# Routing weights of a mixture of experts: turned on VectorE instead of TensorE, and a router tiled over column groups

### Which function is being tuned?

```python
h = _layernorm(x) * (1 + ca) + sa
x = x + ga * attention(h, Wq, Wk, Wv)
h = _layernorm(x) * (1 + cb) + sb           # "norm2", then h2 in the kernel
# feed-forward, flat = h as (tokens, 128):
router_probs = softmax(flat @ router_w + router_b)
topk_probs, topk_idx = top_k(router_probs, 2)
weights = zeros.at[token, topk_idx].add(topk_probs)
shared_out = gelu(flat @ sw1 + sb1) @ sw2 + sb2
h1 = gelu(einsum('td,edh->teh', flat, rw1) + rb1)
expert_out = einsum('teh,ehd->ted', h1, rw2) + rb2
mixed = einsum('ted,te->td', expert_out, weights)
x = x + gb * (shared_out + mixed)
```

### What does the change do?

The router's product is turned round: `router_w`, padded from 8 to 32 columns, is the stationary operand, and each tile of 128 tokens writes its own 32 partitions of the bank. VectorE transposes the logits in blocks of 32x32, and later the weights in the same way; TensorE's `w_transposes`, ScalarE's `weight_rows` and VectorE's `weights_t` are gone. The tables of the routing move from a PSUM bank to SBUF. Whole weights, high and low parts are stored to DRAM in three transfers; the eight broadcasts are issued first, then three loads bring the split form for `expert_bias`, which moves from chunk 3 to chunk 12 of its batch. The second norm and the low part of h2 of batches 2 and 3 move from VectorE to GpSimd. The transposes of batch 3's norm move from step 26 to step 8, the routers of batches 2 and 3 from steps 14 and 31 to 5 and 13, and the routing within the feed-forward layer takes two instructions per step for every batch. The core of the diff:

```diff
     KW = 64 + E
-    WHOLE = 96
+    G = 32
+    WHOLE, HI, LO = range(3)
     PLAIN = 2
-    H2_LATE = ((B - 2, 0), (B - 1, 26))
-    LOGITS_LATE = ((B - 2, 14), (B - 1, 31))
+    H2_LATE = ((B - 2, 0), (B - 1, 8))
+    LOGITS_LATE = ((B - 2, 5), (B - 1, 13))
     VALUES_AT = {(1, 0): 0, (3, 0): 1, (HB * 2, HT - 1): 2, (U - 2, 0): 3}
-    ROUTE_ATTENTION = (6, 6, 6)
-    ROUTE_PASSAGE = (2, 4)
+    ROUTE_ATTENTION = (6, 6, 7)
+    ROUTE_PASSAGE = 10
     WEIGHTS_LO = ((), (), (0,), (1,), (2,), (3, 4), (5, 6), ())
-    NORM2_LAST = 20
-    H2_LO_LATE = ((B - 2, 19), (B - 1, 35))
     AHEAD = 4
     ROUTE_STEPS = 18
-    ROUTE_AT = (0, 3, 2)
-    WT_AT = (12, 12, 11)
+    ROUTE_FROM = {2: 1, 20: 2, 34: 3}
+    BIAS_AT = 12
...
-        wst = sb("wst", [P, T, WHOLE + E])
-        flat_wst = wst[:].rearrange("p t n -> p (t n)")
+        lgt = sb("lgt", [P, T, G])
+        wst = sb("wst", [P, 3, T, G])
+        flat_wst = wst[:].rearrange("p k t g -> p (k t g)")
+        wst_t = sb("wst_t", [P, 3, P])
-        wt_rows = sb("wt_rows", [WHOLE + E, 2, S])
...
-        wt_dram = nc.dram_tensor("wt_dram", [B, E, S], F32).ap()
+        wt_dram = nc.dram_tensor("wt_dram", [B, 3, G, S], F32).ap()
...
-        def in_q_bank(n, width, count):
-            o = (B + n) * T * E
-            t = q_ps[:, o:o + count * width]
+        def table(n, width, count):
+            t = late_sb[:, n * T * E:n * T * E + count * width]
...
-        pr = in_q_bank(0, E, T)
-        pr_left = in_q_bank(1, E, T)
-        is_top = in_q_bank(2, E, T)
-        chosen = (chosen_first, in_q_bank(3, E, T))
-        wt = in_q_bank(4, E, T)
-        er = in_q_bank(5, T, 1)[:, 0]
-        lmax = in_q_bank(6, T, B)
+        logits_ps = q_ps[:, 0:T * G].rearrange("p (t g) -> p t g", t=T)
+        pr = table(0, E, T)
+        pr_left = table(1, E, T)
+        is_top = table(2, E, T)
+        chosen = (chosen_first, table(3, E, T))
+        wt = table(4, E, T)
+        er = table(5, T, 1)[:, 0]
+        lmax = table(6, T, B)
...
+            def load_split(b):
+                sp.wait_ge(wt_t_zeroed, 1)
+                sp.wait_ge(wt_split_stored, 32 * (b + 1))
+                if b >= 2:
+                    sp.wait_ge(accumulated, (b - 1) * NK)
+                for q, kind in ((0, HI), (32, LO), (64, HI)):
+                    sp.dma_start(full(wt_t[q:q + E, b % 2]), wt_dram[b, kind, 0:E]).then_inc(wt_t_in[b % 2], 16)
...
-                sp.wait_ge(wt_rows_ready, b + 1)
-                sp.dma_start(wt_dram[b], wt_rows[WHOLE:WHOLE + E, b % 2]).then_inc(wt_stored, 16)
+                sp.wait_ge(wst_turned, b + 1)
+                sp.dma_start(wt_dram[b, WHOLE].rearrange("g (t n) -> t g n", t=T), wst_t[:, WHOLE]).then_inc(wt_stored, 16)
+                for kind in (HI, LO):
+                    sp.dma_start(wt_dram[b, kind].rearrange("g (t n) -> t g n", t=T), wst_t[:, kind]).then_inc(wt_split_stored, 16)
...
-                    sp.dma_start(wb[b % 2][:, e - 1], wt_dram[b, e - 1:e].to_broadcast([P, S])).then_inc(wb_in[e], 16)
+                    sp.dma_start(wb[b % 2][:, e - 1], wt_dram[b, WHOLE, e - 1:e].to_broadcast([P, S])).then_inc(wb_in[e], 16)
+                load_split(b)
...
+            pool.memset(full(wt_t[:]), 0.0).then_inc(wt_t_zeroed, 1)
...
-            rsqrt_var(1, 2, var_eps2_ready, rstd2_ready)
-            rsqrt_var(1, B - 1, var_eps2_ready, rstd2_ready)
-            for b in range(2, B):
-                router_exp(b)
+            norm2(2)
+            h2_split_lo(2)
+            norm2(B - 1)
+            router_exp(2)
+            h2_split_lo(B - 1)
+            router_exp(B - 1)
...
-            def weight_rows(b):
-                act.wait_ge(wst_transposed, b + 1)
-                if b >= 2:
-                    act.wait_ge(wt_stored, 16 * (b - 1))
-                act.activation(wt_rows[WHOLE:, b % 2], a_ps[WHOLE:WHOLE + E, :], ACT.Copy).then_inc(wt_rows_ready, 1)
...
-            def norm2(b, t):
-                if t == 0:
-                    dve.wait_ge(rstd2_ready, b + 1)
-                    dve.wait_ge(n2_transposed, b)
-                i = dve.tensor_scalar(n2_sb[:, t], x1_sb[:, b, t], mv[:, 1, b, t, 0:1], rstd[:, 1, b, t:t + 1], ALU.subtract, ALU.mult)
-                if t == T - 1:
-                    i.then_inc(n2_ready, 1)
-            def h2_split_lo(b):
-                dve.wait_ge(h2_hi_ready, b + 1)
-                dve.tensor_tensor(h2_lo[:, b], h2[:, b % 2], full(h2_hi[:, b]), ALU.subtract).then_inc(h2_lo_ready, 1)
             def router_logits(b):
...
                     dve.wait_ge(small_in, 64)
-                dve.tensor_tensor(lg[:, b], q_ps[:, b * T * E:(b + 1) * T * E].rearrange("p (t e) -> p t e", t=T),
-                                  rb_sb[:, None, :].to_broadcast([P, T, E]), ALU.add).then_inc(logits_ready, 1)
+                dve.transpose(lgt[:].rearrange("p t g -> p (t g)"), q_ps[:, 0:T * G]).then_inc(logits_turned, 1)
+                dve.wait_ge(logits_turned, b + 1)
+                dve.tensor_tensor(lg[:, b], lgt[:, :, 0:E], rb_sb[:, None, :].to_broadcast([P, T, E]), ALU.add).then_inc(logits_ready, 1)
                 dve.wait_ge(logits_ready, b + 1)
...
                 if b:
-                    dve.wait_ge(wst_transposed, b)
-                step(dve.tensor_copy, wst[:, :, 0:E].bitcast(F32R), wt)
+                    dve.wait_ge(wst_turned, b)
+                step(dve.tensor_copy, wst[:, HI, :, 0:E].bitcast(F32R), wt)
                 yield
-                dve.tensor_copy(wst[:, :, 64:64 + E].bitcast(F32R), wt)
-                step(dve.tensor_copy, wst[:, :, WHOLE:WHOLE + E], wt)
+                step(dve.tensor_copy, wst[:, WHOLE, :, 0:E], wt)
                 assert count[0] == ROUTE_STEPS * (b + 1)
-                dve.tensor_tensor(wst[:, :, 32:32 + E].bitcast(F32R), wt, wst[:, :, 0:E], ALU.subtract).then_inc(wst_ready, 1)
+                dve.tensor_tensor(wst[:, LO, :, 0:E].bitcast(F32R), wt, wst[:, HI, :, 0:E], ALU.subtract).then_inc(wst_ready, 1)
                 yield
-            def weights_t(b):
-                dve.wait_ge(wt_rows_ready, b + 1)
-                if b >= 2:
-                    dve.wait_ge(accumulated, (b - 1) * NK)
-                dve.tensor_copy(wt_t[:, b % 2], a_ps[0:KW, :]).then_inc(wt_t_ready, 1)
+                dve.wait_ge(route_steps_done, count[0])
+                dve.wait_ge(wst_ready, b + 1)
+                if b:
+                    dve.wait_ge(wt_stored, 16 * b)
+                    dve.wait_ge(wt_split_stored, 32 * b)
+                dve.transpose(wst_t[:].rearrange("p k n -> p (k n)"), wst[:].rearrange("p k t g -> p (k t g)")).then_inc(wst_turned, 1)
+                yield
...
-                        route_on(ROUTE_ATTENTION[2])
+                        route_on(ROUTE_ATTENTION[1])
...
-                    route_on(ROUTE_PASSAGE[0])
-                    for t in range(T):
-                        norm2(2, t)
-                    route_on(ROUTE_PASSAGE[1])
+                    route_on(ROUTE_PASSAGE)
...
                     weigh(K + 1)
-                if b + 1 < B:
-                    if b and k == ROUTE_AT[b]:
-                        route = router_steps(b + 1)
-                    if b == 0 or k >= ROUTE_AT[b]:
-                        next(route, None)
+                if ROUTE_FROM.get(K, 1) > 1:
+                    route = router_steps(ROUTE_FROM[K])
+                if K >= min(ROUTE_FROM):
+                    next(route, None)
                 if K > 1:
                 for late, when in LOGITS_LATE:
-                    if K == when + 1:
+                    if K == when + 2:
                         router_logits(late)
-                if b + 1 < B:
-                    if b and k >= ROUTE_AT[b]:
-                        next(route, None)
-                    if k == WT_AT[b] + 3:
-                        weights_t(b + 1)
-                if NORM2_LAST <= K < NORM2_LAST + T:
-                    norm2(B - 1, K - NORM2_LAST)
-                for late, when in H2_LO_LATE:
-                    if K == when:
-                        h2_split_lo(late)
+                if K >= min(ROUTE_FROM):
+                    next(route, None)
                 if b and k == 6:
...
                 else:
-                    pe.wait_ge(wst_ready, b)
+                    pe.wait_ge(logits_turned, b)
                 for t in range(T):
-                    i = pe.matmul(q_ps[:, (b * T + t) * E:(b * T + t + 1) * E], h2[:, b % 2, t * P:(t + 1) * P], router_w, start=True, stop=True)
+                    i = pe.matmul(q_ps[t * G:(t + 1) * G, 0:T * G], router_w, h2[:, b % 2, t * P:(t + 1) * P], start=True, stop=True)
                 i.then_inc(router_mm, 1)
-            def w_transposes(b):
-                pe.wait_ge(wst_ready, b + 1)
-                pe.wait_ge(h2_ready, min(b + 2, B))
-                if b:
-                    pe.wait_ge(wt_t_ready, b)
-                if b >= 2:
-                    pe.wait_ge(out_ready, b - 1)
```

(37 more changed lines are left out.)

### What did one profiled run look like?

How to read it: one execution, slowest core, us unless ns; L and a number is a source line. 1 busy time by engine, 2 the same in 40 slices (tenths; PEclk the granted TensorE clock), 3 DMA queues, 4 the chain that set the end, 5 groups by cost and what they waited for, 6 DMA issues and landing times.

```text
span 167.1 us, 3025 instructions
## 1 busy us (share of the span) xinstructions
PE 160.8 (96%) x834; PEld 129.9 (78%) x834; DVE 141.6 (85%) x394; ACT 132.6 (79%) x247; POOL 48.2 (29%) x59
## 2 busy tenths in 40 slices
PE   7699999999999999999999999999999999999992
PEld 5466778989999878888888787888888888888860
DVE  2888957977997999997799989899999898989842
ACT  3347977898799799988597789889888889888842
POOL 3347066839996030000690000291000000000000
PEclk9999999999999999999999999999999999999999
DMA  4991000000000970000680100085010086010001
GB/s 110 374 426 57 4 0 0 2 4 0 0 0 11 248 255 0 0 0 10 212 287 4 56 6 0 31 268 211 2 65 0 20 273 217 0 65 4 0 0 63
DMA packets 7184, 13.72 MB, mean 82 GB/s; under 512 B 1096, under 2 KB 2016, under 8 KB 6912
## 3 DMA queue, kind: packets, MB, share of 16 engines
q1 hardware_dynamic: 7024, 13.53, 24.2%
q10 hardware_dynamic: 144, 0.00, 0.0%
HBM read 12.42 MB, written 1.11 MB: 81 GB/s over the span
## 4 chain that ended last, share of the span: by engine, by line
PE 90%; DVE 3%; DMA 2%; POOL 2%; ACT 1%; issue 1%; SPq 0%; ACTq 0%
PE bank L970 22%; PE bank L972 22%; PE bank L971 22%; PE bank L1064 9%; PE bank L1038 4%; PE bank L1026 3%; DMA early_sb<-early 2%; PE bank L1091 2%; PE bank L1050 2%; PE bank L1102 1%; PE bank L1080 1%; PE bank L1205 1%; DVE nmax L670 1%; DVE n_sb L644 1%; PE bank L1003 1%
## 5 line engine op out<-in xcount | busy, mean ns | idle before, releaser
L577 ACT ACTIVATE p_sb<-bank,late_sb 128x512 f32<-128x512 f32 x72 | 49.3, 685 | 6.3 <-PE bank L972 5.3
L589 ACT ACTIVATE t_hi<-pt_sb 128x512 fp32r<-128x512 f32 x64 | 40.3, 630 | 6.8 <-DVE pt_sb L906 6.1
L914 DVE TENSOR_TENSOR t_lo<-pt_sb,t_hi 128x512 fp32r<-128x512 f32 x64 | 43.8, 684 | 1.5 <-ACT t_hi L589 1.3
L970 PE MATMUL bank<-t_hi,w_hi 128*128 128x512 f32 x72 | 29.4, 408 | 0.2
L970 PE MATMUL bank<-h_hi,w_hi 128*128 128x512 f32 x72 | 28.9, 402 | 0.0
L972 PE MATMUL bank<-h_hi,w_lo 128*128 128x512 f32 x72 | 28.5, 396 | 0.0
L971 PE MATMUL bank<-t_lo,w_hi 128*128 128x512 f32 x72 | 28.5, 396 | 0.0
L971 PE MATMUL bank<-h_lo,w_hi 128*128 128x512 f32 x72 | 28.5, 396 | 0.0
L972 PE MATMUL bank<-t_hi,w_lo 128*128 128x512 f32 x72 | 28.5, 395 | 0.0
L408 POOL TENSOR_TENSOR ex<-euler,le 128x32 f32<-128x32 f32 x2 | 12.8, 6418 | 39.6 <-DVE le L716 39.6
L906 DVE TENSOR_TENSOR pt_sb<-p_sb,wb_even 128x512 f32<-128x512 f32 x32 | 21.9, 684 | 1.7 <-ACT p_sb L577 1.7
(11 more groups left out here) (132 smaller groups left out, 243.6 us busy)
## 6 DMA issues: line engine op xcount, KB each, us to landing
wb_even<-wt_dram SPq DMA_DIRECT2D x16, 256.0 KB, 5.0
w_sb<-wt_dram SPq DMA_DIRECT2D x16, 256.0 KB, 5.1
w_sb<-w SPq DMA_DIRECT2D x2, 1152.0 KB, 8.2
x_sb<-x SPq DMA_DIRECT2D x3, 256.0 KB, 4.3
out<-x_sb SPq DMA_DIRECT2D x3, 256.0 KB, 2.0
early_sb<-early SPq DMA_DIRECT2D x2, 192.0 KB, 3.8
x_sb<-x SPq DMA_DIRECT2D x2, 128.0 KB, 2.3
out<-x_sb SPq DMA_DIRECT2D x2, 128.0 KB, 1.7
```

What stands on the lines that cost most here:

```text
L577: act.activation(act_sb[:, K % SL], hid_ps[K % AHEAD][:], ACT.Gelu, bias=b1[:, k // HC, k % HC:k % HC + 1]).then_inc(gelu_ready, 1)
L589: act.activation(t_hi[:, K % SL], src[:, K % SL], ACT.Copy).then_inc(t_hi_ready, 1)
L914: dve.tensor_tensor(t_lo[:, K % SL], src[:, K % SL], full(t_hi[:, K % SL]), ALU.subtract).then_inc(t_lo_ready, 1)
L970: pe.matmul(ps, lhs[0], rhs[0], start=start, stop=False)
```

### How long did it take before?

| what | value |
|---|---|
| time, median of 3 runs | 170.21 us (170.01 to 170.56) |
| time of the profiled execution | 168.91 us |
| its span | 167.1 us |
| TensorE (PE), matmuls | busy 160.8 us, 96% |
| TensorE, weight loads (PEld) | busy 129.9 us, 78% |
| VectorE (DVE) | busy 141.6 us, 85% |
| ScalarE (ACT) | busy 132.6 us, 79% |
| GpSimd (POOL) | busy 48.2 us, 29% |
| chain of work that ended last | PE 90%, DVE 3%, DMA 2%, POOL 2% |
| granted TensorE clock | 1.00 of full |

### What was predicted before the run?

The prediction took TensorE to set the time; 1.8 us from weight transposes and 0.8 us from routers summed to 2.6 us less, giving 167.7 us, 8 in 10 between 166.0 and 169.9 us.

### Faster or slower?

Change in run time: +3.2%.

| | before | after |
|---|---|---|
| time, median | 170.11 us (169.45 to 170.56, 4 runs) | 175.44 us (174.77 to 176.24, 4 runs) |
| ratio, 95% interval | | 1.032 (1.026 to 1.037) |
| time of the profiled execution | 168.91 us | 175.37 us |

The change makes the kernel slower by 5.3 us. These lines are from the page of the kernel after: the span, the busy times, the chain that ended last, and from the costliest groups the first matmul of each `accumulate` with the idle time ahead of it.

A forecast was written before the change was run, and what follows sets the result against it.

The forecast's parts named there:

- TensorE is the limit, so what leaves its queue is won: Whole kernel: TensorE, busy 96% of the span, sets the time; only TensorE time taken out counts, unless a new wait returns it.
- The size of the TensorE term: TensorE's queue: weight transposes out, 1.8 us in all; four routers 0.2 us less each on average, 0.8 us; sum 2.6 us.
- Neither is the limit, and this should only soften small stalls: VectorE loses weight copies, two norms, two low parts, gains short block transposes; ScalarE loses four copies; no size given.
- GpSimd has room for two norms and two low parts: GpSimd had idled 6.14 us before batch 3's power; batch 2's norm ends near 55.6 us, before its transposes at 57.98 us.
- The strongest way to slower: At the passage, batch 0's broadcasts or batch 2's norm come late, TensorE stands 3 to 4 us: 171.3 us; slower 0.11.

### Why was the prediction wrong?

The prediction was 167.7 us, a gain of 2.5 us; the time is 175.44 us, a loss of 5.3 us. It took TensorE for the only limit and summed what leaves its queue.

- **TensorE is the limit, so what leaves its queue is won.** True behind step 13 of the 72 feed-forward steps: there TensorE hardly pauses in either kernel, and two sets of weight transposes, 0.44 us each, are won. (The same steps took 84.31 us before and 80.75 us after, but 2.2 us of this are two routers and a norm's transposes that moved ahead of step 13.) It does not hold after the change for the last units of attention and the first 13 steps. In the kernel before both engines were nearly always busy in the last 17.70 us ahead of step 13, TensorE for 17.57 and VectorE for 17.00 us, so VectorE had little to spare; after the change it sets the pace there (23.87 of 24.70 us, TensorE 20.96). A wait of 0.7 and one of 0.5 us for the exponentials appeared in the last units of attention, where TensorE had had transposes and longer routers to do.
- **The size of the TensorE term.** The transposes of the weights were put at 1.8 us in all, 0.45 us a set, and the trace before has 0.44. The routers were put at 0.8 us less. From the start of a router to that of the matmul behind it the time went from 0.81 to 0.35 us: its eight matmuls on four column groups cost 0.04 us each, far under the 0.12 us of full-width matmuls with the same 128 columns. With the slower matmuls on both sides a router went from 0.89 to 0.54 us, 0.35 us less (0.34 for the one of batch 0 within attention), or 1.4 us over four. So the whole term is about 3.2 us, an estimate from these rows, and was put too low at 2.6 us.
- **"Neither is the limit, and this should only soften small stalls", said of VectorE and ScalarE. This is the step that failed.** It counted the instructions that VectorE loses and gains and took their durations as fixed. The durations changed. With the routing tables in SBUF instead of PSUM, the small two-input instructions read both inputs from SBUF, and each waited for the GpSimd pass that was under way: twelve of them took 6.0 us too much. With the tables put back in PSUM and nothing else undone, the kernel took 171.38 us.
- **GpSimd has room for two norms and two low parts.** It has the time, but its passes are not free for VectorE. Two low-part subtractions of VectorE took 1.43 and 1.79 us instead of 0.685, each beside a GpSimd pass over SBUF. One table instruction in the first steps took 1.03 us, and an instruction of four columns on the statistics 0.78 us instead of 0.17. Batch 2's norm ended at 60.05 us and not at the forecast 55.6, since its statistics come from the VectorE that had fallen behind.
- **The strongest way to slower** was seen at the right place, the passage from attention to the feed-forward layer, with the wrong mechanism and size: it named broadcasts or a norm that come late and 171.3 us. At step 2 VectorE went from its own work to the first weighing without idle time, so the broadcasts did not hold it.

The main cause of the 5.3 us is that the routing tables were moved to SBUF while GpSimd was given more passes over SBUF: undoing both gives 4.7 us back (170.73 us; 4.3 us by the ratios to the kernel before on the same chip), undoing the tables alone 4.1 us, undoing GpSimd's parts alone 3.8 us. In the kernel before, moving the tables alone cost 2.2 us (171.89 us, against 169.73). The other part is order: with both undone, doing the routing of batch 1 at the old pace (six instructions at the passage and one per step, not ten and two) gave another 1.7 us and ended at 169.05 us, level with the kernel before. Why that kernel, with 3.2 us less TensorE work by the estimate above, is level and not ahead is only partly shown. In its trace are 1.6 us of waits for exponentials and a low part that the kernel before does not have. Its profiled execution also ran slower at the start, ahead of the first router: sixteen context matmuls of attention that start at 31.32 us in the kernel before start at 33.02 us in it, and from there to the end it took 135.0 us against 135.8. How much of such a start its median holds was not separated, and the rest is open.

The Trainium skill has the mechanism on the page SBUF — State Buffer, section "SBUF: two separate sides": VectorE and GpSimd share a pair of ports under an exclusive lock, which a VectorE operation needs if it has two SBUF inputs and GpSimd reads SBUF, and the loser blocks until the other's instruction ends. The traces agree: the held table instructions end within 0.1 us of the GpSimd pass, and those with one input in PSUM stay at 0.2 us.

### What carries over to other kernels?

Before small VectorE tables are moved from PSUM to SBUF, look for GpSimd passes in the same stretch: an instruction of 0.2 us with two SBUF inputs can come to last as long as what is left of a GpSimd pass, here up to 1.07 us. Work that is given to an idle GpSimd can lengthen VectorE's instructions without adding one, so count it where VectorE sets the pace. And judge the limit by stretch: TensorE time taken out where another engine sets the pace can turn into waiting, as the 0.7 and 0.5 us for exponentials here, and small instructions put into that stretch delay what TensorE waits for.

### What was not expected of the hardware?

**Not every GpSimd instruction holds VectorE up.** In the timeline of the kernel after, the power on GpSimd, four times as long as a pass of the norm, runs beside VectorE's two-input instructions and they keep their length:

```profile
77.47 5.88 POOL L422 TENSOR_TENSOR ex<-euler,le 128x32 f32<-128x32 f32 x1 [7.38 <-DVE le L710]
...
78.65 0.68 DVE L896 TENSOR_TENSOR pt_sb<-p_sb,wb_even 128x512 f32<-128x512 f32 x1
79.25 0.68 DVE L904 TENSOR_TENSOR t_lo<-pt_sb,t_hi 128x512 fp32r<-128x512 f32 x1
```

So the hold is not simply the length of the GpSimd instruction. By the Trainium skill's rule (SBUF — State Buffer, "SBUF: two separate sides") the pair is held for the whole instruction; for the power this trace does not agree, and the trace decides. Why the power differs was not tried. It also works the other way: GpSimd's two passes of the norm took 1.04 us each for batch 2, beside small instructions, and 1.34 and 1.47 us for batch 3, beside VectorE's large ones.

**The same matmuls can run at half pace at the start with the granted clock at 1.00.** Four matmuls of the query projection, before and then after (granted clock from 4 to 12 us: 1.00 in both):

```profile
7.26 1.10 PE L1003 MATMUL bank<-ht,g_f 128*128 128x256 f32 x4 [0.39 <-ACT ht L465]
```

```profile
7.39 2.05 PE L984 MATMUL bank<-ht,g_f 128*128 128x256 f32 x4
```

By the second pair of score matmuls this makes 1.07 us between the two profiled executions (12.09 and 13.16 us), so 1.07 of the 10.0 us at step 13 are not the change's routing. It came and went between executions of the experiments (with the tables alone put back, the profiled execution had that pair at 11.59 us; with the norms on VectorE as well, at 13.08 us; with the old routing pace on top, at 14.16 us), and its cause is open; the times are medians over several executions. From the sixteen context matmuls at 31.32 us in the kernel before to the end, behind this start, the profiled executions took 135.8 us before, 141.2 after, 137.5 with the tables put back, 138.3 with GpSimd's parts put back, 136.3 with both, 135.0 with the old routing pace on top, and 139.2 for the kernel before with its tables in SBUF: the same order as by the medians.
